# The first steps of a graph and mixture-of-experts kernel: token transposes on TensorE, another order of weight work, and a lag of 15 steps

### Which function is being tuned?

```python
# x: (128 graphs, 128 nodes, 256), adj: (128, 128)
xn = _layernorm(x)
# graph part, W1 = W2 = adj, D = N = nodes:
A = jnp.einsum('od,bdn->bon', W1, xn)
C = jnp.einsum('od,bdn->bon', W2, xn) + b[None, :, None]
pre = A[:, :, None, :] + (C - A)[:, :, :, None]
out = jnp.max(jax.nn.relu(pre), axis=-1)
...
x = x + out
# mixture of experts, E = 8, top K = 2, d = 256, DFF = 1024, on the 16384 tokens of layernorm(x)
logits = xf @ Wr + br
probs = jax.nn.softmax(logits, axis=-1)
topk_p, topk_i = jax.lax.top_k(probs, K)
...
h = jax.nn.gelu(jnp.einsum('ecd,edf->ecf', expert_in, W1) + b1[:, None, :], approximate=False)
expert_out = (jnp.einsum('ecf,efd->ecd', h, W2) + b2[:, None, :]).reshape(E * cap, d)
contrib = expert_out[jnp.where(keep, slot, 0)]
y = jnp.zeros((N, d), xf.dtype).at[tok].add(contrib * w_norm[:, None])
...
x = x + y
```

### Which lines change?

The lag goes from 16 to 15 steps. For graphs 0 to 14 TensorE transposes the tokens into PSUM (in the bank of `psy`, not yet in use) and ScalarE copies them to `xta`; from graph 15 on the DMA does it as before. Of the 32 pieces of weights, steps 0 to 11 take 16 (one or two in each) and steps 12, 13 and 14 take 6, 6 and 4, where each of 16 steps took two. The first weight load waits for the first tokens, the next two also for the constants. On GpSimd the inverse deviation comes before the scatter of records, and on SyncE the token loads, the output of graphs and the transposes come before the loads of a tile.

```diff
--- before.py
+++ after.py
@@ -57,7 +57,8 @@
 DEFAULT = (E - 1) * 128 + EMPTY_TILE - (E - 1) * RTILES
 
 XS, WS, HS = 2.0**11, 2.0**8, 2.0**6
-LAG = 16
+LAG = 15
+HEAD = 15
 STEPS = NF + LAG + 3
 
 
@@ -167,6 +168,7 @@
         ps1 = [ctx.enter_context(nc.psum_tensor(f"ps1_{k}", [P, 2 * SLOTS], F32)) for k in range(4)]
 
         psy = ctx.enter_context(nc.psum_tensor("psy", [P, 2, D], F32))
+        ps_xta = psy[:].rearrange("p h d -> p (h d)").bitcast(F16)[:, 0:4 * P]
         psa = ctx.enter_context(nc.psum_tensor("psa", [P, 512], F32))
         psl = ctx.enter_context(nc.psum_tensor("psl", [P, GROUP, 2 * E], F32))
         ps_gnn = psa[:, 2 * P:2 * P + D]
@@ -205,6 +207,8 @@
         xs_done = sem("xs_done")
         rec_hi = sem("rec_hi")
         rec_done = sem("rec_done")
+        xta_psum = sem("xta_psum")
+        xta_done = sem("xta_done")
         gnn_done = sem("gnn_done")
         amax_done = sem("amax_done")
         lg_done = sem("lg_done")
@@ -251,6 +255,13 @@
             j = k // 2
             return w_all[:, j % E, 2 * (j // E) + part, k % 2 * half:(k % 2 + 1) * half]
 
+        def w_pieces(t):
+
+            return range(w_until(t - 1), w_until(t))
+
+        def w_until(t):
+            return 4 * (t + 1) // 3 if t < 12 else min(16 + 6 * (t - 11), 4 * E)
+
         def w_raw(j):
 
             if j >= 2 * E - 2:
@@ -291,8 +302,7 @@
 
             def xta_load(st, off):
                 slot = st.slot(off, 4)
-                if st.later(off, 4):
-                    sp.wait_ge(gnn_done, st.val(off, plus=-3))
+                sp.wait_ge(gnn_done, st.val(off, plus=-3))
                 sp.wait_ge(rec_done, st.val(off, plus=1))
                 sp.dma_start_transpose(xta[:, slot], rec[:, st.slot(off, 8), 0:2 * D].bitcast(F16)).then_inc(xta_in[slot], 16)
 
@@ -311,6 +321,24 @@
                 sp.dma_start(out[TOKENS + h * P:TOKENS + (h + 1) * P, :], zero_rows[:]).then_inc(pad_rows_out, 16)
 
             def body(st):
+                if st.t % 2 == 0 and st.at(-4, GRAPHS):
+                    if st.later(4, 0):
+
+                        for k in range(2):
+                            sp.wait_ge(init_out[st.slot(4, 4) + k], st.val(4, 4, 16, 16))
+                    x_load(st, -4)
+
+                if st.at(1, GRAPHS):
+                    sp.wait_ge(init_done, st.val(0))
+                    src = xin[:, st.slot(1, 8), :]
+                    dst = out_rows.rearrange("(t p) c -> t p c", p=P)
+                    t0 = st.val(1)
+                    dst = dst[t0]
+                    sp.dma_start(dst, src).then_inc(init_out[st.slot(1, 4)], 16)
+                if st.t == GROUP:
+                    sp.dma_start(b2_bc[:], b2.rearrange("(a e) d -> a e d", a=1).broadcast_to([P, E, D])).then_inc(b2_in, 16)
+                if st.later(-1, HEAD) and st.at(-1, GRAPHS):
+                    xta_load(st, -1)
                 off = LAG - 2
                 if st.at(off, NF):
                     tile = st.t - off
@@ -335,27 +363,6 @@
                     src = records.rearrange("(n h p) c -> n p h c", h=2, p=P)[bass.DynSlice(q, 1)]
                     src = src.rearrange("n p h c -> p (n h) c")[:, :, COL_W:ROW]
                     sp.dma_start(meta[:, slot], src).then_inc(meta_in[slot], 16)
-
-                if st.t % 2 == 0 and st.at(-4, GRAPHS):
-                    if st.later(4, 0):
-
-                        for k in range(2):
-                            sp.wait_ge(init_out[st.slot(4, 4) + k], st.val(4, 4, 16, 16))
-                    x_load(st, -4)
-
-                if st.at(1, GRAPHS):
-                    sp.wait_ge(init_done, st.val(0))
-                    src = xin[:, st.slot(1, 8), :]
-                    dst = out_rows.rearrange("(t p) c -> t p c", p=P)
-                    t0 = st.val(1)
-                    dst = dst[t0]
-                    sp.dma_start(dst, src).then_inc(init_out[st.slot(1, 4)], 16)
-                if st.t == 0:
-                    xta_load(st, 0)
-                if st.t == GROUP:
-                    sp.dma_start(b2_bc[:], b2.rearrange("(a e) d -> a e d", a=1).broadcast_to([P, E, D])).then_inc(b2_in, 16)
-                if st.at(-1, GRAPHS):
-                    xta_load(st, -1)
                 if st.t == GRAPHS + 2:
 
                     sp.wait_ge(counts_done, 1)
@@ -438,6 +445,9 @@
                                 ap=tok[:, st.slot(off, 8), h:h + 1], axis=0),
                             in_=res[:, slot, h, :], in_offset=None, compute_op=ALU.add).then_inc(added[slot], 16)
 
+                if st.at(-3, GRAPHS):
+                    inverse_deviation(st, -3)
+
                 if st.t % GROUP in (1, 2):
                     first = st.t % GROUP * 2 - 2
                     goff = GROUP + st.t % 4 - first
@@ -447,9 +457,6 @@
                         records_out(st, goff, st.slot(goff, 8) // GROUP)
                         records_out(st, goff - 1, st.slot(goff, 8) // GROUP)
 
-                if st.at(-3, GRAPHS):
-                    inverse_deviation(st, -3)
-
             for t in range(3):
                 inverse_deviation(Step(t), 0)
             steps(body)
@@ -471,8 +478,12 @@
                     act.wait_ge(w_lo, 2 * (j - 2) + 1)
                 act.activation(w_half(k, 0), w_raw_half(k), ACT.Copy, scale=WS).then_inc(w_hi, 1)
 
-            for j in range(3):
-                w_load(j)
+            for pair in range(2):
+                act.wait_ge(x_in[pair], 16)
+            w_load(0)
+            act.wait_ge(const_in, 16 * 5)
+            w_load(1)
+            w_load(2)
 
             def rec_high(st, off):
                 slot = st.slot(off, 8)
@@ -489,12 +500,14 @@
             act.activation(b1_col[:], ps1[1][:, 0:E * FC], ACT.Copy).then_inc(act_set, 1)
 
             w_high(0)
-            w_high(1)
 
             def body(st):
 
                 if st.t + 3 < 2 * E:
                     w_load(st.t + 3)
+                if st.t < HEAD:
+                    act.wait_ge(xta_psum, st.val(0, plus=1))
+                    act.activation(xta[:, st.slot(0, 4)].rearrange("p c t -> p (c t)"), ps_xta, ACT.Copy).then_inc(xta_done, 1)
                 if st.at(1, GRAPHS):
                     two = st.slot(1, 2)
                     act.wait_ge(amax_done, st.val(0))
@@ -511,9 +524,8 @@
                     if st.later(GROUP, GROUP):
                         act.wait_ge(routed, st.val(GROUP, GROUP))
                     act.activation(r["E"][:], r["D"][:], ACT.Exp).then_inc(exp_done, 1)
-                if st.t < 2 * E - 1:
-                    w_high(2 * st.t + 2)
-                    w_high(2 * st.t + 3)
+                for k in w_pieces(st.t + 1):
+                    w_high(k)
 
                 off = LAG
                 if st.at(off, NF):
@@ -565,6 +577,8 @@
 
             def w_low(k):
 
+                if k >= 4:
+                    dve.wait_ge(w_lo, k // 2 * 2 - 2)
                 dve.wait_ge(w_hi, k + 1)
                 dve.scalar_tensor_tensor(w_half(k, 1), w_raw_half(k), WS, w_half(k, 0),
                                          ALU.mult, ALU.subtract).then_inc(w_lo, 1)
@@ -822,8 +836,8 @@
                     dve.scalar_tensor_tensor(res[:, slot], psy[:], 1 / (HS * WS),
                                              b2_bc[:, bass.DynSlice(e, 1), :].broadcast_to([P, 2, D]),
                                              ALU.mult, ALU.add).then_inc(y_read, 1)
-                if st.t < 2 * E:
-                    w_low(2 * st.t)
+                for k in w_pieces(st.t)[:1]:
+                    w_low(k)
                 if st.at(-3, GRAPHS):
                     do_aggr(st, -3)
                 if yt:
@@ -834,8 +848,8 @@
                     ins.then_inc(res_done, 1)
                 if nxt:
                     do_rec_lo(st, -1)
-                if st.t < 2 * E:
-                    w_low(2 * st.t + 1)
+                for k in w_pieces(st.t)[1:]:
+                    w_low(k)
 
                 off = LAG
                 if st.at(off, NF):
@@ -958,7 +972,14 @@
 
                 if st.at(0, GRAPHS):
                     pe.wait_ge(rec_done, st.val(0, plus=1))
-                    pe.wait_ge(xta_in[st.slot(0, 4)], st.val(0, 4, 16, 16))
+                    if st.later(0, HEAD):
+                        pe.wait_ge(xta_in[st.slot(0, 4)], st.val(HEAD, 4, 16, 16))
+                    else:
+                        for c in range(4):
+                            ins = pe.transpose(ps_xta[:, c * P:(c + 1) * P],
+                                               rec[:, st.slot(0, 8), c * P:(c + 1) * P].bitcast(F16), ident[:])
+                        ins.then_inc(xta_psum, 1)
+                        pe.wait_ge(xta_done, st.val(0, plus=1))
                     slot = st.slot(0, 8)
                     if st.t % GROUP == 0 and st.later(0, GROUP):
                         pe.wait_ge(lg_read, st.val(0, GROUP))
```

### What did one profiled run look like?

How to read it: one execution, slowest core, us unless ns; L and a number is a source line. 1 busy time by engine, 2 the same in 40 slices (tenths; PEclk the granted TensorE clock), 3 DMA queues, 4 the chain that set the end, 5 groups by cost and what they waited for, 6 DMA issues and landing times.

```text
span 1624.7 us, 49370 instructions
## 1 busy us (share of the span) xinstructions
PE 1506.2 (93%) x14183; PEld 1326.3 (82%) x14183; DVE 1062.8 (65%) x3740; ACT 977.2 (60%) x2128; POOL 870.0 (54%) x803
## 2 busy tenths in 40 slices
PE   1138999999999999999999999999999999999996
PEld 0016888888888888888888888888888888888885
DVE  5886767766666766777766766766767666444332
ACT  4446666666666666666666666666666666445552
POOL 3464555555665565555555665565555555533333
PEclk9998999999999999999999999999999999999999
DMA  9854665665565555766555665555665565733332
GB/s 297 250 154 105 112 112 110 98 114 114 113 114 112 108 105 111 114 109 116 97 111 113 111 117 114 105 112 105 114 110 112 95 108 93 132 51 51 55 55 27
DMA packets 350469, 180.98 MB, mean 111 GB/s; under 512 B 261584, under 2 KB 339856, under 8 KB 350096
## 3 DMA queue, kind: packets, MB, share of 16 engines
q1 hardware_dynamic: 288560, 90.89, 28.3%
q0 software_dynamic: 51168, 70.16, 26.2%
q10 hardware_dynamic: 10496, 16.78, 3.2%
HBM read 35.96 MB, written 89.61 MB: 77 GB/s over the span
## 4 chain that ended last, share of the span: by engine, by line
PE 91%; DVE 3%; issue 1%; DMA 1%; POOL 1%; ACT 0%; SPq 0%; POOLq 0%; DVEq 0%; ACTq 0%
PE psy L989 44%; PE ps L886 43%; PE psa L886 2%; POOL records L415 1%; PE psl L886 1%; DMA xta<-rec 1%; DVE w_all L569 1%; DMA h<-in_L_ffn_b 1%; DVE xs L586 0%; PE pss L928 0%; DVE stats L575 0%; PE pss L923 0%; DVE amax L871 0%; DVE rec L592 0%; PE pss L900 0%
## 5 line engine op out<-in xcount | busy, mean ns | idle before, releaser
L436 POOL DMA_INDIRECT out<-res,tok x270 | 464.1, 1719 | 548.6 <-DVE res L832 468.2
L886 PE MATMUL ps<-xt,w_all 128*128 128x256 f16 x6480 | 734.0, 274 | 1.3 <-ACT h L529 0.8
L989 PE MATMUL psy<-w_all,hidden 128*128 x6480 | 729.3, 273 | 1.1 <-DVE res L822 1.1
L886 PEld LDWEIGHTS ps<-xt,w_all 128*128 x6480 | 635.4, 98 | 79.2 <-issue 3.7
L989 PEld LDWEIGHTS psy<-w_all,hidden 128*128 128x128 f16 x6480 | 633.1, 98 | 75.3 <-issue 1.3
L848 DVE SCALAR_TENSOR_TENSOR hidden<-h,hidden 128x512 f16<-128x512 f32 x540 | 349.9, 690 | 417.1 <-ACT hidden L542 415.2
L529 ACT ACTIVATE h<-ps,b_col 128x256 f32<-128x256 f32 x1080 | 429.8, 474 | 235.0 <-PE ps L886 176.9
L415 POOL DMA_INDIRECT records<-rec,dest x256 | 269.5, 1053 | 155.8 <-issue 85.6
L542 ACT ACTIVATE hidden<-h 128x512 f16<-128x512 f32 x540 | 313.2, 641 | 0.0
L501 ACT ACTIVATE shift<-amax,gb_col 128x1 f32<-128x1 f32 x128 | 37.8, 295 | 210.0 <-DVE amax L871 210.0
L483 ACT ACTIVATE rec<-xs 128x256 f16<-128x256 f32 x128 | 53.4, 417 | 168.3 <-DVE xs L586 164.3
(11 more groups left out here) (117 smaller groups left out, 712.0 us busy)
## 6 DMA issues: line engine op xcount, KB each, us to landing
xin<-in_x SPq DMA_DIRECT2D x64, 256.0 KB, 3.2
out<-xin SPq DMA_DIRECT2D x128, 128.0 KB
w_all<-in_L_ffn_W ACTq DMA_DIRECT2D x14, 1024.0 KB, 6.2
out<-res,tok POOLq DMA_INDIRECT x270
records<-rec,dest POOLq DMA_INDIRECT x256
records<-pad_rec SPq DMA_DIRECT2D x18, 132.5 KB, 4.4
xt<-records SPq DMA_TRANSPOSE x135, 4.2
meta<-records SPq DMA_DIRECT2D x135, 9.0 KB, 3.1
```

What stands on the lines that cost most here:

```text
L436: pool.indirect_dma_start(out=out, out_offset=bass.IndirectOffsetOnAxis(ap=tok[:, st.slot(off, 8), h:h + 1], axis=0), in_=res[:, slot, h, ...
L886: ins = pe.matmul(psum, a, b, start=n == 0, stop=n == len(parts) - 1)
L989: ins = pe.matmul(psy[:, h, :], hidden[:, slot, k, c * SLOTS + h * P:c * SLOTS + (h + 1) * P], w, start=c == 0 and n == 0 and h == 0, stop ...
```

### How fast was the old version?

| | |
|---|---|
| time, median of 3 (lowest to highest) | 1625.46 us (1625.38 to 1626.73) |
| profiled execution | 1626.4 us, its span 1624.7 us |
| TensorE busy | 1506.2 us (93%) |
| VectorE, ScalarE, GpSimd busy | 1062.8, 977.2, 870.0 us |
| chain that ended last, share on TensorE | 91% |
| TensorE idle before the router's product `psl`, of it for the DMA of `xta` | 43.3 us, 33.6 us |
| 32 low halves of weights on VectorE | about 1.2 us each |

### What was predicted before the run?

TensorE was taken to bound the kernel from its second tile on, VectorE nearest before it; 17 us removed less 8 to 9 us added moves the start about 10 us, giving 1615 us, range 1606 to 1621 us.

### Faster or slower?

The kernel now needs 5.8% more time.

| | before | after |
|---|---|---|
| time, median of 4 (lowest to highest) | 1625.42 us (1625.31 to 1626.73) | 1720.09 us (1718.8 to 1723.05) |
| ratio, 95% interval | | 1.0583 [1.0565, 1.0601], slower |
| span of the profiled execution | 1624.7 us | 1718.1 us |
| TensorE's second tile starts | 130.69 us | 129.48 us |
| from there to the end of the span | 1494.0 us | 1588.6 us |

A forecast was written before the change was run, and what follows sets the result against it.

The forecast's parts named there:

- from there TensorE hardly waits: From TensorE's second tile, 130.69 us, on: TensorE bounds the kernel, so only the start moves and some 1494 us stay.
- The second tile's records are now wanted one step earlier: At TensorE's second tile: records wanted while GpSimd still scatters, an added cost of some 2 us.
- 16.7 us removed: Before the second tile: graph step 4.7 us, VectorE's waits 9 us, constants perhaps 3 us; the prediction wrote 17 us.
- 8.5 us added: Before the second tile: weight work 4 us, ScalarE's copy 2, late records 2, graph's products 0.5; written as 8 to 9.
- the waits of VectorE for the inverse deviation and for the graph product: In the start: waits of 7.1 and 5.0 us, most of them to go, taken as 9 us removed.
- The new pass through ScalarE's copy: First part, TensorE through ScalarE: adds some 0.3 us in most steps, 2 us or so in sum.
- TensorE's wait for the constants: At the start, until 14.6 us: weight loads no longer run beside the constants, perhaps 3 us removed.
- A shorter lag: Before the second tile: one VectorE graph step goes, 7.08 us less two weight pieces of 1.21 us, 4.7 us.
- the packed weight work: In the start: six pieces in a step can hold VectorE's next low half of the tokens, estimated 4 us added.
- The strongest way to a slower kernel: In the start: packed steps 12 to 14 and late scatter stall ScalarE and VectorE over 17 us; 1629 us, slower 0.04.

### Why was the prediction wrong?

The prediction was 1615 us, from 1606 to 1621 us, with a chance of 0.88 for faster. The kernel took 1720.09 us, against 1625.42 us before.

**The main cause.** The lag of 15 steps puts the load of a tile into the step in which GpSimd still scatters the records that the tile may hold, so the tile comes too late, once in every group of four graphs. In a stall at 740 us GpSimd issued the last scatter from 739.76 to 740.99 us, SyncE issued the tile's transposing load at 743.49 us and its `meta` (the tokens' numbers and routing weights) at 744.93 us; TensorE then stood for 2.72 us and VectorE for 5.34 us. Over the whole run TensorE waited 59.2 us for tiles (`xt`), in 29 waits, and 22.4 us more for VectorE's results (`res`), and VectorE waited 137.8 us for `meta`. With the lag alone put back to 16, the changed kernel took 1624.18 us, and the waits for `xt` and `meta` shrank to one each, of 2.5 and 1.8 us. With the lag kept at 15 but the tile list moved so that the tile which waits for the scatter comes one step later, it took 1622.38 us, and TensorE was busy in the whole of the middle 1180 us. These are two different edits that have in common the step they put back between scatter and load, and each brought the time back. (The second reads the list one entry beyond what is sure to be filled, so it shows the cause and isn't yet a kernel to be used.)

**The step that failed: "from there TensorE hardly waits. So the change is worth what it moves this start; the rest, some 1494 us, stays".** The rest became 1588.6 us. That TensorE hardly waited was true of the schedule before, where 15.0 us lay between the issue of a new group's tile and its use, and a tile's load lands some 4 us after its issue (median 4.2 us there). The change takes one step of TensorE from that distance, 11.0 us (742.62 to 753.65 us), and in the stalled kernel the load also goes out 1.7 us later within TensorE's step, about 0.6 us of it by GpSimd's order. What remained, 2.4 us, was less than a load needs. The reading took a full engine as a property of the stage, not of its slack. Of the 94.6 us by which this part grew, 74.9 us are idle time of TensorE (88.5 against 13.5 us); its busy time grew by 19.7 us, of which 7.1 us are longer first matmuls of a tile (741.1 against 734.0 us in the whole trace) and the other 12.6 us weren't followed.

**The term that was counted once.** "The second tile's records are now wanted one step earlier, while GpSimd still scatters, which gives back some 2 us" names the right mechanism. TensorE waited 6.51 us for that tile, and the wait recurs: 29 times in the trace. The prediction treated it as an event of the start, though the code that makes it (each first tile of a new list) runs once in four steps to the end.

**The start, forecast 10 us earlier, came 1.2 us earlier.** The forecast's own terms give less than its 10 us: 16.7 us removed less 8.5 us added are 8.2 us, so 1617 us and not 1615. The largest part of what is missing is the second tile's late records, forecast at 2 us: with only the tile list moved, the second tile began at 122.29 us in place of 129.48, so they cost 7.2 us. Some terms were right: the waits of VectorE for the inverse deviation and for the graph product, 12.1 us, did go. The new pass through ScalarE's copy held TensorE for 17.9 us in its 15 steps, but none of it shows as a wait of VectorE for the graph product. TensorE's wait for the constants fell from 14.6 to 7.5 us, 7 us where "perhaps 3" stood. A shorter lag moved the second tile from 129.76 us (changed kernel, lag 16) to 122.29 us (lag 15 with the moved list), 7.5 us where 4.7 were forecast. Mis-sized too is the packed weight work, "I estimate 4 us": with two pieces in each step at a lag of 16 the second tile started at 122.44 instead of 129.76 us, and the time was 1616.9 instead of 1624.18 us, so it costs 7.3 us. VectorE waited 16.5 us for ScalarE's high half of the tokens, against 0.5 us in the kernel before and 9.9 us with even pieces; 3.57 us of it fell in each of the first two packed steps. The changed kernel's timeline of ScalarE and VectorE in the first of them:

```profile
82.11 1.20 DVE L583 SCALAR_TENSOR_TENSOR w_all<-w_all 128x1024 f16<-128x1024 f32 x1
...
84.39 1.04 ACT L479 ACTIVATE w_all<-w_all 128x1024 f16<-128x1024 f32 x1
85.33 0.58 ACT L510 ACTIVATE xta<-psy 128x512 f16<-128x512 f16 x1
...
86.54 0.40 ACT L494 ACTIVATE rec<-xs 128x256 f16<-128x256 f32 x1
...
86.97 0.43 DVE L606 SCALAR_TENSOR_TENSOR rec<-xs,rec 128x256 f16<-128x256 f32 x1 [3.57 <-ACT rec L494]
```

ScalarE may run ahead of VectorE by four or five pieces at most, since the raw weights lie where later halves are written. With six pieces in a step it stands until VectorE's next piece ends, at 83.3 us, then has to finish two pieces of its last step, the copy and the graph's output before the high half that VectorE waits for.

So the rest of the change, the transposes on TensorE, the later weight loads and the new orders together, did what was hoped for: without the shorter lag and the packed pieces it moved the second tile 8.3 us ahead (122.44 against 130.69 us), and that kernel is the fastest measured, 1616.9 against 1626.01 us for the kernel before beside it.

**The other side was seen with the wrong reason.** The strongest way to a slower kernel was given as stalls of the packed steps and the late scatter inside the start, and 1629 us. The start didn't grow at all; the 95 us are a cost that comes back with every group.

**GpSimd's and SyncE's orders.** GpSimd's new order costs 11 us at a lag of 15: with the old one the changed kernel took 1708.98 us. In the changed kernel's stall at 740 us the last scatter ended 0.5 us after TensorE had started the product ahead of the late tile (740.99 and 740.51 us), with the old order together with it (731.59 and 731.58 us). SyncE's new order wasn't priced in the prediction at all. At a lag of 15 it saves much: the kernel before with only its lag cut to 15 took 1901.65 us, as SyncE stood before the tile for 475.3 us in the middle 1180 us, in 22 waits, with the next tokens behind it; with SyncE's new order as well it took 1717.35 us.

The Trainium skill, "Perfetto Trace Analysis", section "Optimization Strategy", advises to find the gaps on the engine that should be saturated and the semaphore that each waits for, and adds that a gap which keeps repeating can mean that buffers are short. The first half led straight to the cause here. The second was not the reason in this case: the gap ahead of one tile in each group, 2.0 us on average, closed when only the list moved, with the same four buffers of `xt` and `meta`.

A tile's load can't simply be issued earlier, and the Trainium skill says why: its page "DMA: Bandwidth & Descriptors", section "Two DMAs through the same engine are not ordered", has only the completion semaphore as the order between a write and a read of it. The changed kernel waits on just that, 25 times and 289.8 us in the middle 1180 us of SyncE's trace, so the distance has to come from the schedule.

What stays open: with the list moved, the second tile starts 7.5 us earlier than at a lag of 16, but the time is only 1.8 us shorter (1622.38 against 1624.18 us; 4.5 us between the two profiled executions, which were the fastest of the one and the slowest of the other). The traces show part of it: behind the second tile TensorE waited 3.39 us for VectorE's routing (`chosen`) and 1.55 us more in the next step, where the kernel with a lag of 16 waited 1.70 us, and two tiles later its lead was 5.7 us. The rest wasn't followed. A lag of 15 with the list moved and even weight pieces wasn't run, so whether the shorter lag is worth anything on top of 1616.9 us isn't known.

### What carries over to other kernels?

Before a pipeline's lag is cut, take each producer and consumer that it separates and read from the trace the time between the moment the data are ready and the moment they are used, at the tightest place of the period; a full engine says nothing of how much of that is left. Here one step of 11.0 us came off 15 us, of which a load needs about 4, and the start's gain was lost many times over. Multiply each wait that a change makes by how often its code runs, and on a queue that works in order put last what may wait long.

### What did the runs show of the hardware?

A wait of TensorE can cost more than itself, since the granted clock may fall with it. In the kernel before with a lag of 15, TensorE stood up to 8.7 us in each group, and its mean granted clock in the middle stretch was 0.92 where it was 1.00 before:

```profile
160.00:1340.00 1180.00, 1014.98 (x9212) 879.06 (x9210) 674.74 (x2466) 626.16 (x1379) 546.45 (x527) 0.92 0.47 91
```

Behind one of these waits, of 8.66 us, the clock was 0.50 (the level of 1.2 GHz) in the first 1.41 us, and the 48 matmuls that began there took 6.51 us where 48 take 5.40 us at the full clock of 2.4 GHz. This agrees with the Trainium skill, "TensorE: Matmul & The Clock Gate", section "Part 1: The HAM clock gate (the "warmup" mystery)", by which 1.2 GHz is the state without activity and 2.4 GHz has to be earned by it. Behind the short waits of the changed kernel it happened seldom, and the length of the wait alone doesn't tell when: of its 24 waits in the middle stretch three were followed by slow matmuls, the first two shown here, and one of 3.07 us was not. The clock of that stretch was 0.99.

```profile
271.76 7.13 PE L900 MATMUL ps<-xt,w_all 128*128 128x256 f16 x48 [2.40 <-DMA xt<-records]
...
367.56 7.08 PE L900 MATMUL ps<-xt,w_all 128*128 128x256 f16 x48 [3.58 <-DMA xt<-records]
...
796.99 5.41 PE L900 MATMUL ps<-xt,w_all 128*128 128x256 f16 x48 [3.07 <-DMA xt<-records]
```

The other surprise is how far a blocked queue reaches: SyncE's wait for one tile held up tokens of a graph four steps ahead. A lag of 15 cost 276 us with the tile's loads first in SyncE's order and 92 us with them last, so the blocked queue added 184 us, twice what the late tile itself costs.
